# Dispatch kernel: eight early blocks from two batches' counts, and a 128-row middle product with zero weights

### Which function is being tuned?

```python
x = x + attention(layernorm(x), ctx)            # 16 heads of 8, 77 keys a batch
h = layernorm(x)                                # 2048 tokens
scores = softmax(h @ gate_w.T); idx = top_k(scores + gate_b, 2)
expert(h) = silu((h @ w1 + b1) * (h @ w3 + b3)) @ w2 + b2     # 128 -> 176 -> 128
x = x + sum_of_the_two_chosen(score * expert(h)) + shared_expert(h)
```

### Which lines change?

The table's early part holds 8 blocks (4 pairs) and is made from the counts of batches 0 and 1, where it held 16 blocks from batches 0 to 2. Their loads wait for the sends of those two batches only. The ring has 11 entries (the four new ones lie in `pt[0]`). One shared step moves from the end to behind the four early pairs. SyncE reads the rows of several pairs ahead of the wait. The router of batch 2 runs in the last attention slots and its tie-breaking and score split move from GpSimd to VectorE; the router of batch 3 runs one step earlier. The middle product of the second block takes all 128 rows against weights whose upper 64 rows are zero, and always from the resident array, so the third load of a pair is gone. Results lie in `zs` in an order in which each partition reads 4 KB in one piece for each batch.

```diff
-RING = 7
+RING = 11
+XRING = 7
-NEARLY = 16
+NEARLY = 8
-SEQ = [("shared", s) for s in range(FRONT)] + [("pair", s) for s in range(NSB)] + [("shared", s) for s in range(FRONT, NSH)]
+LATE_AHEAD = 2
+SEQ = [("shared", s) for s in range(FRONT)] + [("pair", s) for s in range(NES)] + [("shared", FRONT)] \
+    + [("pair", s) for s in range(NES, NSB)] + [("shared", s) for s in range(FRONT + 1, NSH)]
...
-        xblk = [x_all[:, k * 2 * ROW:(k + 1) * 2 * ROW] for k in range(RING)]
+        xblk = [x_all[:, k * 2 * ROW:(k + 1) * 2 * ROW] for k in range(XRING)] \
+            + [pt[0][:, k * 2 * ROW:(k + 1) * 2 * ROW] for k in range(RING - XRING)]
...
-                sp.dma_start(w2_up[k][HS:P, :], w2m[HS:P, bass.ds(second * D, D)]).then_inc(blk_in[k], 16)
...
-            sp.wait_ge(sent, 16 * 2 * NT * (B - 1))
-            for s in range(RING):
-                load_pair(s)
+            early = [fetch(s) for s in range(NES)]
+            sp.wait_ge(sent, 16 * 2 * NT * 2)
+            for s in range(NES):
+                load_pair(s, early[s])
...
+            late = [fetch(s) for s in range(NES, NES + LATE_AHEAD)]
...
-            sp.wait_ge(sent_last, 16 * 2 * NT)
+            sp.wait_ge(sent_last, 16 * 2 * NT * 2)
...
+            results = zs[0:2 * B * S, :].rearrange("(p i s) d -> p i s d", p=P, s=2)
-                sp.dma_start(zl[b], zs[2 * b * S:2 * (b + 1) * S, :].rearrange("(t p s) d -> p t s d", p=P, s=2)).then_inc(zl_in[b], 16)
+                sp.dma_start(zl[b], results[:, b * NT:(b + 1) * NT]).then_inc(zl_in[b], 16)
...
@@ vector, attention slots
+                if i == NI:
+                    block_counts(0)
+                    router_scores(B - 2)
+                    router_softmax(B - 2)
+                if i == NI + 1:
+                    ties_here(B - 2)
+                    choose(B - 2)
+                    carry_step(B - 2)
...
@@ vector, block steps
                 if j == 0:
-                    router_softmax(B - 2)
-                if j == 2:
                     slots(B - 2)
                     places(B - 2)
+                    split_here(B - 2)
+                    weights(B - 2)
                 if j == 3:
+                    router_scores(B - 1)
...
+                if j == 3:
+                    choose(B - 1)
+                    carry_step(B - 1)
+                if j == 4:
+                    slots(B - 1)
+                    places(B - 1)
+                    split_here(B - 1)
+                    weights(B - 1)
+                if j >= 2:
+                    move_y(j - 2)
+                if j == 2:
                     block_rows(0)
                     note_taken()
...
-                if j == 6:
+                if j == 5:
                     block_counts(1)
-                if j == 7:
                     block_rows(1)
...
@@ tensor
                 if j < 2:
                     pe.wait_ge(lg_sub, NI)
+                    pe.wait_ge(cnt_read, 1)
...
-                    pe.wait_ge(blk_in[k], 48 * (s // RING + 1))
+                    pe.wait_ge(blk_in[k], 32 * (s // RING + 1))
...
-                pe.matmul(y0, hm[0:HS, :], w2m_sb[0:HS, c0], start=False, stop=True)
-                wm = w2m_sb[HS:P, c1] if kind == "shared" else w2_up[s % RING][HS:P, :]
-                pe.matmul(y1, hm[HS:P, :], wm, start=False, stop=True).then_inc(y_ready, 1)
+                pe.matmul(y0, hm[0:HS, :], w2b_sb[0:HS, c0], start=False, stop=True)
+                pe.matmul(y1, hm, w2z_sb[:, c1], start=False, stop=True).then_inc(y_ready, 1)
...
@@ tensor, block steps
-                if j == 3:
-                    turn_x2(B - 1)
+                if j == 0:
+                    rank_tokens(B - 2)
+                    turn_ao(B - 1)
...
-                if j == 5:
-                    rank_tokens(B - 1)
...
-                if j == 3:
+                if j == 2:
                     router(B - 1)
+                if j == 4:
+                    rank_tokens(B - 1)
```

More of the change, by code:

```diff
@@ L71, with build @@
 V_END = V_GB + E
-def build(nc, x, ctx_t, w_q, w_kv, w_out, gate_wt, gate_last, w_up, up_last, w2a, w2m, w2c, vecs, consts, fill, out, xs, zs):
+def build(nc, x, ctx_t, w_q, w_kv, w_out, gate_wt, gate_last, w_up, up_last, w2a, w2b, w2z, w2c, vecs, consts, fill, out, xs, zs):
     f32, f32r, bf16 = mybir.dt.float32, mybir.dt.float32r, mybir.dt.bfloat16
@@ L98, in build @@
         gw_last_sb = sb("gw_last_sb", E)
-        w2_up = [sb(f"w2_up{k}", D) for k in range(RING)]
-        w2a_sb, w2m_sb, w2c_sb = (sb(f"w2{n}_sb", (E + 1) * D) for n in "amc")
+        w2a_sb, w2b_sb, w2z_sb, w2c_sb = (sb(f"w2{n}_sb", (E + 1) * D) for n in "abzc")
         k_f = sb("k_f", B * Z)
@@ L167, in small_ps, with counts_ps @@
             return ps_x[:, k * NT * E:(k + 1) * NT * E] if b >= 2 else ps_lg[:, k * BANK + QUART:k * BANK + QUART + NT * E]
+        def counts_ps(k):
+            return ps_lg[:, 2 * BANK + QUART:2 * BANK + QUART + E] if k == 0 else ps_x[:, 2 * NT * E:2 * NT * E + E]
         def uv_banks(j, c0, c1):
@@ L257, in _, with fetch, load_pair @@
             sp.dma_start(w2a_sb[:, :], w2a).then_inc(w2_in, 16)
-            sp.dma_start(w2m_sb[:, :], w2m).then_inc(w2_in, 16)
+            sp.dma_start(w2b_sb[0:HS, :], w2b).then_inc(w2_in, 16)
+            sp.dma_start(w2z_sb[:, :], w2z).then_inc(w2_in, 16)
             sp.dma_start(w2c_sb[0:HC + 1, :], w2c).then_inc(w2_in, 16)
             sp.dma_start(xs[DEAD:DEAD + E * P, :], fill[E * P:2 * E * P, :]).then_inc(dead_in, 16)
-            def load_pair(s):
+            def fetch(s):
+                _, rows = nc.values_load_multi_w_load_instructions(
+                    tab[0:1, NBLK + 2 * s:NBLK + 2 * s + 2], [SP_ENGINE], min_val=0, max_val=XROWS - P,
+                    skip_runtime_bounds_check_because="a block's row follows from counts that sum to 4096")
+                return rows
+            def load_pair(s, rows):
                 k = s % RING
@@ L286, in _ @@
                 sp.dma_start(xs[bass.ds(rows[e], P), :], fill[e * P:(e + 1) * P, :]).then_inc(fill_in, 16)
-            for s in range(RING, NES):
-                load_pair(s)
             sp.wait_ge(tab_ready, 2)
+            late = [fetch(s) for s in range(NES, NES + LATE_AHEAD)]
             sp.wait_ge(dead_in, 16)
             sp.wait_ge(fill_in, 16 * E)
-            sp.wait_ge(sent_last, 16 * 2 * NT)
+            sp.wait_ge(sent_last, 16 * 2 * NT * 2)
             for s in range(NES, NSB):
-                load_pair(s)
+                load_pair(s, late[s - NES] if s < NES + LATE_AHEAD else fetch(s))
             for k in range(RING):
                 sp.wait_ge(z_done[k], 32 * len(range(k, NSB, RING)))
+            results = zs[0:2 * B * S, :].rearrange("(p i s) d -> p i s d", p=P, s=2)
             for b in range(B):
-                sp.dma_start(zl[b], zs[2 * b * S:2 * (b + 1) * S, :].rearrange("(t p s) d -> p t s d", p=P, s=2)).then_inc(zl_in[b], 16)
+                sp.dma_start(zl[b], results[:, b * NT:(b + 1) * NT]).then_inc(zl_in[b], 16)
             for b in range(B):
@@ L377, in send @@
             def send(b, tiles):
-                if tiles[0] == 0:
+                if 0 in tiles:
                     pool.wait_ge(pads, 11)
@@ L384, in send @@
                     i = b * NT + t
-                    done = sent_last if b == B - 1 else sent
+                    done = sent_last if b >= 2 else sent
                     pool.indirect_dma_start(xs, bass.IndirectOffsetOnAxis(ap=idx_a[:, i:i + 1].bitcast(u32), axis=0),
@@ L449, in _ @@
             split_scores(1)
+            send(1, range(NT))
             second_copy(2)
-            send(1, range(NT))
-            break_ties(2)
-            chosen_scores(2)
+            send(2, range(1))
             rstd2_step(3)
-            split_scores(2)
-            send(2, range(NT))
+            send(2, range(1, NT))
             second_copy(3)
@@ L551, in _ @@
                     move_pt(i - 1, 1)
+                if i == NI:
+                    move_x2(B - 2)
                 if t == 2 and b >= 1:
                     move_aot(b - 1)
-                if t == 0 and b >= 2:
+                if t == 0 and b >= 2 and i < NI:
                     move_x2(b - 2)
@@ L557, in _ @@
                     q_upper(QUERY_SLOTS.index(i) + 1)
+                if t == 3 and b >= 1:
+                    normalise2(b - 1)
                 if i < NI:
@@ L563, in _ @@
                     move_xt(QUERY_SLOTS.index(i + 1) + 1)
-                if t == 3 and b >= 1:
-                    normalise2(b - 1)
                 if t == 1 and b >= 2:
@@ L571, in _ @@
                     move_block(j + 1)
+                if j == 0:
+                    move_aot(B - 1)
                 if j == 3:
-                    move_x2(B - 1)
-                if j == 4:
                     router_exp(B - 1)
@@ L577, in _ @@
                     move_u(j)
-                if j == 0:
-                    move_aot(B - 1)
+                if j == 2:
+                    move_x2(B - 1)
```

(105 more changed lines are left out.)

### Where does the old version spend its time?

How to read it: one execution, slowest core, us unless ns; L and a number is a source line. 1 busy time by engine, 2 the same in 40 slices (tenths; PEclk the granted TensorE clock), 3 DMA queues, 4 the chain that set the end, 5 groups by cost and what they waited for, 6 DMA issues and landing times.

```text
span 238.7 us, 4203 instructions
## 1 busy us (share of the span) xinstructions
PE 178.0 (75%) x1308; PEld 143.2 (60%) x1308; DVE 149.2 (62%) x372; ACT 108.3 (45%) x215; POOL 119.6 (50%) x143
## 2 busy tenths in 40 slices
PE   0744998996999699859866708789598969999400
PEld 0613887895998599859645506567475747666300
DVE  4469979879689978961588461865244443444244
ACT  0413864755674556462536302355364555655000
POOL 2299750401972277227825720377746554756400
PEclk9999999999999799979997965999999999999955
DMA  6300101189030011001100112245333332311195
GB/s 172 141 3 3 18 5 7 9 323 413 35 114 25 17 37 57 4 0 45 45 0 25 45 47 61 69 117 139 105 95 94 84 109 74 104 37 49 47 329 191
DMA packets 20392, 19.68 MB, mean 82 GB/s; under 512 B 8211, under 2 KB 17299, under 8 KB 20100
## 3 DMA queue, kind: packets, MB, share of 16 engines
q1 hardware_dynamic: 17681, 14.62, 20.5%
q0 software_dynamic: 2304, 4.79, 5.5%
q10 hardware_dynamic: 387, 0.01, 0.1%
HBM read 13.42 MB, written 6.91 MB: 85 GB/s over the span
## 4 chain that ended last, share of the span: by engine, by line
PE 25%; DVE 21%; DMA 14%; SPq 13%; issue 12%; POOL 9%; ACT 5%; POOLq 1%
PE ps_m L1016 7%; PE ps_t L997 5%; DVE lg L630 4%; DVE mx L626 4%; DMA zs<-vw,x_all 4%; DMA w_up<-w2m 4%; SPq L273 4%; POOL xs L386 3%; PE ps_lg L1117 3%; DMA vw<-zs 3%; POOL xs L388 3%; SPq L274 3%; SPq L266 2%; PE ps_lg L984 2%; SPq L286 2%
## 5 line engine op out<-in xcount | busy, mean ns | idle before, releaser
L395 POOL DMA_INDIRECT zs<-vw,x_all x40 | 38.6, 964 | 23.0 <-DVE vw L824 15.7
L1117 PE MATMUL ps_lg<-w_up_sb,xbt 128*128 (+1 forms) x112 | 40.4, 485 | 0.3 <-ACT xbt L520 0.3
L1016 PEld LDWEIGHTS ps_m<-vw,pt 128*128 128x128 f32 x320 | 38.2, 194 | 1.6 <-issue 1.0
L1016 PE MATMUL ps_m<-vw,pt 128*128 128x99 f32 (+1 forms) x320 | 38.9, 277 | 0.0
L802 DVE TENSOR_TENSOR lg<-ps_lg,lg 128x352 f32<-128x352 f32 x28 | 14.7, 524 | 31.8 <-ACT lg L526 30.1
L487 ACT ACTIVATE lg<-lg 128x1232 f32<-128x1232 f32 x16 | 19.7, 1231 | 30.1 <-DVE lg L630 30.1
L997 PE MATMUL ps_t<-cst,lg 128*128 128x128 f32 x160 | 26.3, 302 | 7.8 <-ACT lg L487 4.6
L495 ACT ACTIVATE pt<-ps_t 128x512 f32<-128x512 f32 (+1 forms) x48 | 23.3, 518 | 12.6 <-PE ps_t L997 12.2
L997 PEld LDWEIGHTS ps_t<-cst,lg 128*128 128x128 f32 x160 | 20.0, 157 | 11.7 <-ACT lg L487 6.5
L386 POOL DMA_INDIRECT xs<-xpa,idx_a x16 | 15.9, 996 | 20.3 <-DVE xpa L750 16.1
L810 DVE SCALAR_TENSOR_TENSOR h_sb<-lg 128x352 f32<-128x352 f32 x28 | 14.7, 525 | 16.0 <-ACT lg L538 15.4
(11 more groups left out here) (170 smaller groups left out, 354.9 us busy)
## 6 DMA issues: line engine op xcount, KB each, us to landing
x_all<-xs SPq DMA_DIRECT2D x40, 66.0 KB, 1.9
vw<-zs SPq DMA_DIRECT2D x4, 512.0 KB, 5.9
w_up_sb<-w_up SPq DMA_DIRECT2D x1, 1584.0 KB, 6.8
up_last_sb<-up_last SPq DMA_DIRECT2D x1, 1584.0 KB, 10.1
out<-acc SPq DMA_DIRECT2D x4, 256.0 KB, 2.7
x_all<-x SPq DMA_DIRECT2D x1, 768.0 KB, 6.5
w_up<-w2m SPq DMA_DIRECT2D x20, 32.0 KB, 2.1
zs<-vw,x_all POOLq DMA_INDIRECT x40, 2.3
```

Of the source, the lines that this page charges most:

```text
L395: pool.indirect_dma_start(zs, bass.IndirectOffsetOnAxis(ap=xblk[k][:, i * ROW + P:i * ROW + P + 1].bitcast(u32), axis=0), yo[k][:, i * D:( ...
L1016: last = pe.matmul(ps_m[:, o + w0:o + w1], tile_of(pt[i % 2], c), vw[:, v0 + w0:v0 + w1], start=(c == 0), stop=(c == NZC - 1))
L1117: last = pe.matmul(dst, tile_of(xbt[j % 2], i), w_up_sb[:, cols], start=True, stop=True)
```

### How fast was the old version?

| what | value |
|---|---|
| time, median of 3 (lowest to highest) | 241.12 us (240.09 to 241.16) |
| profiled execution: time / span | 240.84 us / 238.7 us |
| TensorE matmul busy | 178.0 us (75%) |
| VectorE / ScalarE / GpSimd busy | 149.2 / 108.3 / 119.6 us |
| TensorE matmul busy, 130 to 150 us | 11.86 us of 20 |
| TensorE matmul busy, 150 to 220 us | 60.70 us of 70 |
| TensorE waiting for pair loads from 125 us on | 15.1 us in 8 waits, longest 8.1 |
| mean granted TensorE clock | 0.934 |

### What was predicted before the run?

The kernel waits for blocks, not arithmetic: fifth pair at about 155, fifteen steps of 2.73 us put the last pair at 196, a shorter end makes the span 223, plus 2.1 gives 225 us, range 218 to 233.

### Did it help?

New time over old: 0.9638, so faster.

| | before | after |
|---|---|---|
| time, median (lowest to highest) | 240.61 us (239.22 to 241.16) | 232.27 us (230.55 to 235.74) |
| ratio after / before, 95% interval | | 0.9638 [0.9547, 0.9728] |
| span of the profiled execution | 238.7 us | 228.4 us |
| TensorE busy | 178.0 us (75%) | 183.4 us (80%) |
| turn of the first pair | 143.99 us | 134.55 us |

The kernel is 3.6% faster (1 - 0.9638). Ratios leave out executions that were disturbed, which here is the slowest of the four after (235.74 us, mean granted clock 0.892); medians count them all.

What follows compares the result with a forecast made beforehand.

Steps and rivals of the forecast that it cites:

- First pair and fifth pair: Start of the block steps: first pair at about 137 us instead of 144, fifth at about 155 with little idle time.
- Its case for a slower kernel: Attention tail: batch 2's router chain delays batch 3's sends, fifth pair starts after 170, about 243 us; chance 0.03.
- The time of a step: Block steps: 64-row and 128-row products one after the other cost no more than side by side; fifteen steps of 2.73 us.
- Ring and third load: Block steps behind the fifth pair: ring of eleven and shorter load sequence should keep TensorE fed; no separate saving given.
- The end: Last pair to the end, 29.4 us before: one shared step fewer gives back about 1.3, contiguous reads perhaps 1.
- the first term: Read of the results at the end: contiguous 4 KB reads give back perhaps 1 of the 7.06 us.
- The second: Behind the last pair: one shared step instead of two gives back about 1.3 us.

### Why was the prediction right, and where its steps were wrong?

The forecast was 225 us (218 to 233), faster. Measured were 232.27 us and a ratio of 0.9638, so the direction was right and the time inside the range, but near its upper end: the point was 7 us too low.

**Main cause of the outcome.** The gain comes from ending the wait of the block steps for tokens, and as far as these runs go what carries it is that the last two batches' routing is done earlier. Batch 2's last send is issued at 126.53 us instead of 137.06, and the first pair starts at 134.55 instead of 143.99, with no wait where it had 8.14 us. Batch 3's tokens begin to be sent at 137.51 us instead of 152.62, and the first pair that needs all batches (154.61) has no wait either. The part in the change's name does not carry it. With two batches' counts and the earlier early loads alone on the old kernel, batch 3's sends began only at 148.87 us, the wait moved from the first pair (8.1 us) to the fifth (7.7 us), and the kernel took 242.11 us, 1.007 of the kernel before. In the kernel after with the early loads waiting for batch 2's sends too, no wait for a load came back. With the early blocks made from three batches again as well, and the extra shared step behind the eighth pair, none came back either, and the stretch from the first shared step to the end took 115.2 us against 115.7; that kernel took 234.71 us, 2.4 us more than the kernel after. In its trace the extra time lies ahead of the block steps, where there is a stretch at half the clock. The routers' move was not run by itself, and SyncE's reading of rows ahead of the wait, and one shared step moved up behind the early pairs, were in every run that kept the gain. So the order of the events is shown by the traces, and the routers' share is reached by taking out the other parts.

**First pair and fifth pair: right.** The prediction had the first pair at about 137 us, the sends of batch 3 near 139 and the fifth pair at about 155 with little idle time. They came at 134.55, 137.51 and 154.61. Its case for a slower kernel, batch 2's router stretching the attention tail, did not come up: the first shared step starts at 112.67 us, and at 113.56 before.

**The time of a step: wrong.** The prediction reasoned that two 64-row products side by side take 0.43 us, so that a 64-row product followed by a 128-row one would cost no more: 2.73 us a step. It measured 3.01. This is the step that failed. It counted the rows of the products and not the change between them: the products start 0.32 us apart going into the 64-row product and 0.41 us going out of it, where full ones start 0.22 apart. A lone 64-row product holds TensorE as long as two side by side (0.41 and 0.42 us). With both middle products over 128 rows the step was 2.76 us and the kernel took 226.57 us (ratio 0.9438); with the old pair of 64-row products and the old third load it was 2.76 us and 226.45 us (0.9443). Fifteen steps at 0.28 us more than predicted are 4.2 us, and the fifth pair was 0.4 us early, so the last pair came at 199.78 us instead of 196: 3.8 us of the miss. The Trainium skill, "TensorEngine Tiling (Array Packing)", section "Key Properties", says that a change of the array's tiling mode drains TensorE. By that rule both the old form (one change in, one out, two products at once between them) and the new one pay for the changes, and only the new one gets nothing for it; the spacings agree.

**Ring and third load: right that TensorE would be fed, wrong about what feeds it.** The prediction gave the credit to the ring of eleven and the shorter load sequence. With a ring of seven the kernel took 231.14 us (0.9625, the same), and with the third load of each pair back no wait for a load appeared. The seven later waits of the old kernel, 7.0 us in all (the longest 2.66), went with the early sends; a natural reading is that GpSimd's scatters, which stood behind the late sends there until 162.74 us and begin at 152.91 us after, give the buffers back in time. The ring of seven and the third load were not run together, nor the ring of seven with steps of 2.76 us, so this reading is argued and not shown. The prediction also laid too much on the loads: of the 12.7 us by which the 19 old steps were longer than unhindered ones, 5.1 lie in the first three, where no pair load is waited for. There TensorE waited 2.35 us for VectorE, and the first ran at a low clock right behind the long wait (0.54 granted from 140 to 150 us; its up products took 2.55 us instead of 1.36).

**The end: neither of its two terms is shown.** It expected 1 us from reads of 4 KB in one piece and 1.3 us from having one shared step less behind the last pair. From the first read's issue to the end it was 13.27 us before and 12.28 after, which looks like the first term. But the old kernel with two batches' counts alone, which reads in the old way, took 12.33 us for the same stretch (241.2 less 228.87), so the 1.0 us is within what two executions with the old reads differ by. The second gave nothing: the last scatter is issued 13.78 us behind the last pair's turn before (223.06 less 209.28) and 13.91 after (213.69 less 199.78), and the reads wait for the scatters. With both middle products over 128 rows, the last pair's results left PSUM (where TensorE writes them) 10.81 us behind its turn instead of 11.83, but the last scatter was issued after 13.49, because four scatters in a row, 1.26 us apart, stood one behind the other on GpSimd. Together the end is 0.8 us shorter instead of 2.3, which is the other 1.5 us of the miss in the span (228.4 against 223).

**The rest of the distance** to the median is spread between executions: the profiled one took 230.55 us, the median is 232.27. The mean granted clock of the three that count ran from 0.898 (233.21 us) to 0.942 (230.55 us).

### What carries over to other kernels?

When a wait ends last on early data, ask what the next consumer waits for before paying to feed the first one: freeing the first pair alone moved 8 us of waiting to the fifth. Where products over part of the array's rows are mixed with full ones, read the starts of neighbours in the trace, not the row counts. In this kernel partial products side by side, or all of them filled up with zeros, cost the same (226.45 and 226.57 us), and one left alone between full ones cost 5.7 us more. A saving of 1 us at the end of a kernel needs more than one trace of each form: two executions with the old reads differed by 0.9 us there. And before two traces are compared by their spans, line them up at an event that both have (here the first shared step) and look at the granted clock ahead of it.

### What did the runs show of the hardware that was not expected?

A 64-row f32 product alone between full ones makes a block step 0.25 us longer than a 128-row product with half its rows zero does (3.01 against 2.76 us). Its weights, and those of the product behind it, start to load only with their products (156.88 and 157.29 us), while between full products the load starts 0.11 us ahead.

The same instructions in the attention tail took 4.3 to 4.6 us instead of 2.5 in executions in which the granted clock was at 0.50 (1.2 GHz) from 106 us on. TensorE had waited 2.1 us for ScalarE's exponentials at 102 us in the kernel after, too, where the clock was back at 0.96 in that stretch; what decides between the two was not found.
